# Audio tower of three blocks: half-width strips for the mixes, earlier second half of y, both outputs in one slot

### What is the reference?

```python
h = tok(x, tok_w)                       # softmax over neighbouring pairs of positions
h = h + attn(layernorm(h), ...)         # RWKV-6
h = h + ffn(layernorm(h), ...)          # 8 experts, 512 picked rows each, of 2048 tokens

# attn, B sequences, C = 256 channels, H = 16 heads of K = 16, A = 32, D = 64
sx = shift(x) - x
xxx = x + sx * time_maa_x
m = tanh(xxx @ tm_w1).reshape(B, T, 5, A)
delta = einsum('btfa,fac->btfc', m, tm_w2)
xw, xk, xv, xr, xg = [x + sx * (maa[i] + delta[:, :, i]) for i in range(5)]
r, k, v, g = xr @ Wr, xk @ Wk, xv @ Wv, silu(xg @ Wg)
w = exp(-exp(time_decay + tanh(xw @ td_w1) @ td_w2))
# for every step t:  a = k_t v_t^T;  y_t = r_t (state + u a);  state = w_t state + a
yn = groupnorm(y) * ln_w + ln_b
attn = (yn * g) @ Wo
# ffn: out_e = gelu(x[tok] @ W1[e] + b1) @ W2[e] + b2, weighted and added back at tok
```

### Which lines change?

The three small matrices come from the host laid out in strips: the two of the mixes in three parts of 64 (two factors of 32 each, the last one twice), td_w2 twice over. A projection to 64 rows is done as two matmuls side by side on TensorE's columns, one for each half of the tokens, into the upper and lower 64 partitions of a bank; tanh then reads 128 partitions of half the columns. The next product takes one half of the tokens from the rows of one strip and the other half from the other, in two turns with a semaphore wait between, both chunks' banks being filled together. rk gets its own buffer instead of sharing the mixes'. The host fills what VectorE zeroed before, and fewer DMAs load it. The first kv multiply of each half of the units reads k from SBUF (k_s) instead of from PSUM (k_ps), and the first two scans of a half, instead of the first, read w from SBUF. In the tail, y's second half and what follows are moved to earlier slots, and out1 gets a front bank, in the same slot as out0. Experts, loads of their weights, ScalarE's tables, the experts' layer norm and the scatter have other slots.

```diff
...
-FRONT_SLOT = {"m": 12, "m4": 18, "td": 17, "ww0": 20, "ww1": 20, "v0": 18, "v1": 19, "k0": 21, "k1": 22, "r0": 24, "r1": 25,
+FRONT_SLOT = {"ma": 12, "mb": 13, "mc": 18, "td": 17, "ww0": 20, "ww1": 20, "v0": 18, "v1": 19, "k0": 21, "k1": 22, "r0": 24, "r1": 25,
...
-               (NG - 1, 4): "gelu", (NG - 1, 8): "exp", (NG - 1, 12): "gelu", (NG - 1, 29): "gelu", (NG - 1, 31): "gelu",
-               (NG, 4): "gelu", (NG, 9): "exp", (NG, 11): "gelu", (NG, 28): "exp", (NG, 29): "gelu", (NG + 1, 8): "exp"}
+               (NG - 1, 4): "gelu", (NG - 1, 12): "gelu", (NG - 1, 29): "gelu", (NG - 1, 31): "gelu",
+               (NG, 7): "exp", (NG, 9): "gelu", (NG, 28): "exp", (NG, 29): "gelu", (NG + 1, 7): "exp"}
...
-TAIL_SLOT = {"var1": 9, "out0": 18, "out1": 20}
-TAKE_0, TAKE_1 = 23, 7
-NORM_STEP, AFFINE_STEP, GATE_STEP = (2, 12), (3, 13), (5, 15)
+OUT_SLOT = 11
+TAIL_SLOT, SECOND_OUT = {"var1": 6, "out0": OUT_SLOT}, {"out1": OUT_SLOT}
+TAKE_0, TAKE_1 = 23, 5
+NORM_STEP, AFFINE_STEP, GATE_STEP = (2, 8), (3, 9), (5, 10)
...
-NORM_SLOT = {"mean": 22, "var": 25, "turn0": 28, "turn1": 29, "turn2": 30}
...
-EXPERT_AT = [(n * UNITS + u) for n, u in ((NG - 1, 4), (NG - 1, 13), (NG - 1, 28), (NG, 5), (NG, 11), (NG, 16), (NG, 21), (NG, 26))]
+NORM_SLOT = {"mean": 15, "var": 20, "turn0": 23, "turn1": 24, "turn2": 25}
...
+EXPERT_AT = [(n * UNITS + u) for n, u in ((NG - 1, 3), (NG - 1, 13), (NG - 1, 28), (NG, 8), (NG, 13), (NG, 18), (NG, 22), (NG, 26))]
...
-LOAD_AT = {(1, 3): 0, (1, 13): 1, (1, 23): 2, (3, 1): 3}
-SCATTER_SLOT = {6: (0, 1), 10: (2, 3, 4), 14: (5, 6, 7)}
+LOAD_AT = {(1, 3): 0, (1, 13): 1, (1, 23): 2, (2, 31): 3}
+SCATTER_SLOT = {2: (0, 1), 5: (2,), 7: (3, 4, 5), 13: (6, 7)}
...
+        if kind == "front" and tail is not None:
+            uses += [(n, slot, 3, use, tail) for use, slot in SECOND_OUT.items()]
...
     return u % BATCH * (K // BATCH) + u % K // BATCH
 
 
-def lora_rows(f):
-
-    first = f * LORA if f < NMIX - 1 else (f - 1) * LORA
-    return slice(first, first + LORA)
+LORA_STRIPS = ((0, 2), (1, 3), (4, 4))
+
+
+def lora_part(f):
+
+    return next((part, strips.index(f)) for part, strips in enumerate(LORA_STRIPS) if f in strips)
 
 
 def wait(eng, sem, value):
...
 
         w_tok, w_r, w_k, w_v, w_g, w_o = (sb(n, [P, NC, C]) for n in ("w_tok", "w_r", "w_k", "w_v", "w_g", "w_o"))
-        tm_w1 = sb("tm_w1", [P, NC, NMIX * LORA])
-        tm_w2 = sb("tm_w2", [P, NMIX, C])
-        td_w1 = sb("td_w1", [P, NC, P])
+        tm_w1 = sb("tm_w1", [P, NC, len(LORA_STRIPS) * DW])
...
-        m_buf = sb("m_buf", [P, 3 * GT])
-        m_a, m_b, td_h = (m_buf[:, n * GT:(n + 1) * GT] for n in range(3))
+        m_parts = sb("m_parts", [P, len(LORA_STRIPS), GT // 2])
+        td_h = sb("td_h", [P, GT // 2])
         mixed = sb("mixed", [P, 3, NC, GT])
-        rk = m_buf[:, 0:NC * GT].rearrange("p (c n) -> p c n", n=GT)
+        rk = sb("rk", [P, NC, GT])
         w_s = sb("w_s", [P, NC, GB, T])
         k_s = sb("k_s", [P, NC, GT])
         r_s = sb("r_s", [P, 2, NC, GB, T])
...
-        SMALL = 1 + NMIX + 2 + 4
+        SMALL = 4 + 4
 
         def x_f(f):
             return mixed[:, MIX_PART[f]]
...
             load_square(sp, tm_w1, "tm_w1", small_ready)
-            sp.wait_ge(zeroed, PADS)
-            for f in range(NMIX):
-                sp.dma_start(tm_w2[lora_rows(f), f, :], d["tm_w2"][f * LORA:(f + 1) * LORA, :]).then_inc(small_ready, 16)
-            sp.dma_start(td_w1[:, :, 0:DW], d["td_w1"].rearrange("(c p) n -> p c n", p=P)).then_inc(small_ready, 16)
-            sp.dma_start(td_w2[0:DW, :], d["td_w2"]).then_inc(small_ready, 16)
+            load_square(sp, tm_w2, "tm_w2", small_ready)
+            load_square(sp, td_w1, "td_w1", small_ready)
+            sp.dma_start(td_w2[:], d["td_w2"]).then_inc(small_ready, 16)
             load_square(sp, w_k, "Wk", big_ready)
             load_square(sp, w_r, "Wr", big_ready)
             sp.dma_start(slots[:], d["slots"]).then_inc(biases_ready, 16)
...
                     .then_inc(fill, 1)
+
+            pairs = count(1)
+
+            def dense_halves(use, g, weights, moving):
+
+                bank, _, fill, _ = place(use, g)
+                free(pe, use, g)
+                half = cols(g) // 2
+                for i in range(NC):
+                    for h in range(2):
+                        last = nc.tensor.matmul(bank[h * DW:(h + 1) * DW, 0:half], weights(i),
+                                                moving(i)[:, h * half:(h + 1) * half], start=(i == 0), stop=(i == NC - 1))
+                last.then_inc(fill, 1)
+
+            def paired(name, g, weights, moving, height, first):
+
+                half = cols(g) // 2
+                for c in range(NC):
+                    free(pe, f"{name}{c}", g)
+                for turn in range(2):
+                    for c in range(NC):
+                        bank, _, fill, _ = place(f"{name}{c}", g)
+                        h = (c + turn) % 2
+                        rows = slice(h * DW + first, h * DW + first + height)
+                        nc.tensor.matmul(bank[:, h * half:(h + 1) * half], weights[rows, c * P:(c + 1) * P],
+                                         moving[rows, 0:half], start=True, stop=True)                             .then_inc(fill if turn else strips_done, 1)
+                    if turn == 0:
+
+                        pe.wait_ge(strips_done, NC * next(pairs))
 
             def choose_rows():
 
...
+                if use in SECOND_OUT:
+                    tail_use(use, g)
+                    return
                 chunk = int(use[-1]) if use[-1].isdigit() else 0
...
                     dense(use, g, lambda i: mean_w[:], lambda i: sq_xxx[:, i, :])
-                elif use in ("m", "m4"):
-                    if g == 0 and use == "m":
+                elif use in M_USES:
+                    if g == 0 and use == "ma":
                         pe.wait_ge(small_ready, 16 * SMALL)
                     wait(pe, xxx_ready, (g + 1) * NC)
-                    first = 0 if use == "m" else LORA
-                    dense(use, g, lambda i: tm_w1[:, i, first:first + P], lambda i: sq_xxx[:, i, :])
+                    first = M_USES.index(use) * DW
+                    dense_halves(use, g, lambda i: tm_w1[:, i, first:first + DW], lambda i: sq_xxx[:, i, :])
                 elif use.startswith("delta"):
-                    f = int(use[-2])
-                    was_read(pe, "m" if f < NMIX - 1 else "m4", g)
-                    single(use, g, tm_w2[:, f, out], m_a if f < NMIX - 1 else m_b)
+
+                    if chunk == 0:
+                        f = int(use[-2])
+                        part, strip = lora_part(f)
+                        was_read(pe, M_USES[part], g)
+                        paired(f"delta{f}", g, tm_w2[:, part, :], m_parts[:, part, :], LORA, strip * LORA)
                 elif use == "td":
                     wait(pe, xf_added[0], g + 1)
-                    dense(use, g, lambda i: td_w1[:, i, :], lambda i: x_f(0)[:, i, :])
+                    dense_halves(use, g, lambda i: td_w1[:, i, :], lambda i: x_f(0)[:, i, :])
                 elif use in ("ww0", "ww1"):
-                    was_read(pe, "td", g)
-                    single(use, g, td_w2[:, out], td_h)
+                    if chunk == 0:
+                        was_read(pe, "td", g)
+                        paired("ww", g, td_w2, td_h, DW, 0)
                 else:
                     f, weight = {"k": (1, w_k), "v": (2, w_v), "r": (3, w_r), "g": (4, w_g)}[use[0]]
                     wait(pe, xf_added[f], g + 1)
...
         def _(dve):
-            nc.vector.memset(tm_w2[:], 0.0).then_inc(zeroed, 1)
-            nc.vector.memset(td_w1[:], 0.0).then_inc(zeroed, 1)
-            nc.vector.memset(td_w2[:], 0.0).then_inc(zeroed, 1)
             nc.vector.memset(mean_w[:], 1.0 / C).then_inc(made, 1)
             nc.vector.memset(eps4[:], 4 * EPS).then_inc(made, 1)
             nc.vector.memset(eps1[:], EPS).then_inc(made, 1)
...
                 wait(dve, scanned, count + PAIR - KV_RING * PAIR)
-                wait(dve, k_placed, g * NC + u // K + 1)
-                keys = k_ps[:, 0:cols(g)].unsqueeze(1).to_broadcast([P, PAIR, cols(g)])
+                c = u // K
+                if u % K == 0:
+
+                    was_read(dve, f"k{c}", g)
+                    keys = k_s[:, c, 0:cols(g)]
+                else:
+                    wait(dve, k_placed, g * NC + c + 1)
+                    keys = k_ps[:, 0:cols(g)]
+                keys = keys.unsqueeze(1).to_broadcast([P, PAIR, cols(g)])
                 at = count % VREP_RING
                 nc.vector.tensor_tensor(kv[:, count // PAIR % KV_RING, :, 0:cols(g)], vrep[:, at:at + PAIR, 0:cols(g)],
                                         keys, ALU.mult).then_inc(kv_ready, PAIR)
                     wait(dve, decay_ready, g * NC + NC)
                 wait(dve, kv_ready, g * UNITS + u + 1)
```

(55 more changed lines are left out.)

### Where does the old version spend its time?

One profiled execution on the slowest core, in us unless ns is written; L12 is line 12 of the kernel. 1 busy time (PEld: TensorE's weight loads), 2 busy tenths in 40 slices (PEclk: granted clock), 3 DMA queues, 4 the chain that ended last, 5 costly groups with the idle time before them and its releaser, 6 DMA issues. The chain is left out here.

```text
span 409.5 us, 4401 instructions; the slowest of 8 cores (394.2 to 409.5 us)
## 1 busy us (share of the span) xinstructions
PE 345.0 (84%) x1286; PEld 175.5 (43%) x1286; DVE 328.0 (80%) x392; ACT 142.2 (35%) x246; POOL 225.6 (55%) x198
## 2 busy tenths in 40 slices
PE   4798999775999887589975886999999689969993
PEld 4543443211333221124422353564465468657571
DVE  2777819799987999999599998896799795598722
ACT  1141252151033434323243445513375315221630
POOL 3000028356895995599476755796488538545200
PEclk9878888765788876699996999899999888998999
DMA  6803075539557353455342836628757969999002
GB/s 143 204 8 101 13 176 140 158 105 286 134 150 198 108 148 100 115 186 151 101 111 64 249 91 189 204 76 278 192 136 182 302 168 283 191 320 316 4 0 84
DMA packets 32842, 63.11 MB, mean 154 GB/s; under 512 B 4144, under 2 KB 27696, under 8 KB 32816
## 3 DMA queue, kind: packets, MB, share of 16 engines
q1 hardware_dynamic: 21568, 35.46, 32.0%
q10 hardware_dynamic: 11248, 27.34, 22.8%
HBM read 58.67 MB, written 4.12 MB: 153 GB/s over the span
## 5 line engine op out<-in xcount | busy, mean ns | idle before, releaser
L1052 POOL TENSOR_TENSOR rs<-r_s,state 128x500 f32<-128x500 f32 x128 | 152.5, 1207 | 63.4 <-DVE state L863 58.9
L863 DVE TENSOR_TENSOR_SCAN state<-w_ps,kv 128x500 f32<-128x500 f32 x120 | 139.5, 1181 | 0.0
L848 DVE TENSOR_TENSOR kv<-vrep,k_ps 128x1000 f32<-128x1000 f32 x64 | 74.9, 1171 | 16.6 <-ACT k_ps L1112 7.3
L441 POOL TENSOR_TENSOR mixed<-mixed,xn 128x500 f32<-128x500 f32 x34 | 41.3, 1234 | 75.4 <-DVE mixed L966 75.3
L712 PE MATMUL y_ps<-rs,value_sum 128*32 128x500 f32 x256 | 39.5, 697 | 6.7 <-DVE y L881 5.5
L543 PE MATMUL front<-m_buf,tm_w 128*128 128x500 f32 x80 | 42.3, 667 | 2.0 <-ACT m_buf L1233 2.0
L966 DVE SCALAR_TENSOR_TENSOR mixed<-front,params,sx 128x500 f32<-128x500 f32 x40 | 28.1, 727 | 17.0 <-PE front L543 16.9
L609 PE MATMUL front<-x_got,weights 128*128 128x104 f32 x256 | 33.9, 292 | 6.0 <-DMA weights<-in_W 3.2
L609 PEld LDWEIGHTS front<-x_got,weights 128*128 128x128 f32 x256 | 32.3, 205 | 13.6 <-issue 9.1
L535 PE MATMUL front<-ahead_buf,mean_w 128*128 128x500 f32 x32 | 22.6, 846 | 14.2 <-ACT ahead_buf L1294 7.5
L1168 ACT ACT_TABLE_LOAD x25 | 32.1, 1283 | 5.1 <-issue 2.2
(11 more groups left out here) (129 smaller groups left out, 455.5 us busy)
## 6 DMA issues: line engine op xcount, KB each, us to landing
vrep<-v_rows SPq DMA_DIRECT2D x128, 250.0 KB, 4.0
weights<-in_W ACTq DMA_DIRECT2D x32, 512.0 KB, 10.1
ahead_buf<-in_x ACTq DMA_DIRECT2D x3, 1000.0 KB, 5.6
v_rows<-v_f ACTq DMA_DIRECT2D x8, 250.0 KB, 4.5
ahead_buf<-lists ACTq DMA_DIRECT2D x6, 298.0 KB, 14.2
out<-h_res ACTq DMA_DIRECT2D x3, 500.0 KB, 2.8
ahead_buf<-in_x SPq DMA_DIRECT2D x1, 1000.0 KB, 9.0
xn<-lists ACTq DMA_DIRECT2D x1, 298.0 KB, 16.7
```

The lines of the kernel that those rows point to most:

```text
L441: last = engine.tensor_tensor(by_seq(x_f(f)[:, c, 0:cols(g)]), by_seq(x_f(f)[:, c, 0:cols(g)]), xn[:, c, 0:SIZES[g], 1:T + 1], ALU.add)
L848: nc.vector.tensor_tensor(kv[:, count // PAIR % KV_RING, :, 0:cols(g)], vrep[:, at:at + PAIR, 0:cols(g)], keys, ALU.mult).then_inc(kv_read ...
L863: nc.vector.tensor_tensor_scan(state[:, u % RING, 1:cols(g) + 1], w, kv[:, (g * UNITS + u) // PAIR % KV_RING, u % PAIR, 0:cols(g)], 0.0, A ...
L1052: nc.gpsimd.tensor_tensor(rs[:, (g * UNITS + u) % RS_RING, 0:cols(g)], r, state[:, u % RING, 0:cols(g)], ALU.mult) \
```

### How long did it take before?

| | |
|---|---|
| time, median of 3 runs (lowest, highest) | 412.65 us (408.35, 415.76) |
| the profiled execution's own time | 411.31 us |
| its span, slowest core (all cores) | 409.5 us (394.2 to 409.5) |
| TensorE busy / VectorE / GpSimd / ScalarE | 345.0 / 328.0 / 225.6 / 142.2 us |
| mean granted TensorE clock, that core | 0.871 |

### What was expected?

VectorE was taken to set the pace in the walks, 47 to 52 us busy in each 56 us, with TensorE close behind. Sum: 412.65 - 10 - 2 - 1 + 3 = 402.65, rounded to 403 us, range 396 to 411.

### Did it help?

The kernel now needs 2.0% more time.

The change made the kernel slower: 417.76 us median (415.61 to 421.32, 10 runs) against 412.81 us (407.59 to 416.27, 10 runs) of the kernel before on the same chip, ratio 1.0203 with a 95% interval of 1.0126 to 1.0281: slower beyond the noise, though not surely by 2%. The profiled execution took 418.26 us, with spans of 404.9 to 416.4 us on the eight cores.

What follows compares the result with a forecast made beforehand.

Steps and rivals of the forecast that it cites:

- The last weights are asked for two slots later, 3 us lost: Behind the last scan: the last expert's weights, 16.00 us on the chain, are requested two slots later; estimated 3 us lost.
- The strongest way to the other side: DMA engines leave a gap, last weights land 6 us late, VectorE waits only move: about 416 us; over 2% slower: 0.04.
- The first pair's reads from SBUF end the k_ps wait of 7.3 us: VectorE in the walks: its 7.3 us wait for k_ps goes, since the first pair reads SBUF.
- Both outputs in one slot end most of the outputs' wait, 8 of 11.7 us: VectorE in the walks: 8 of its 11.7 us wait for outputs goes, since both come long before the add.
- A third of the mixes' wait, 5.6 of 16.9 us: VectorE in the walks: of its 16.9 us wait for the mixes' products, a third, 5.6 us, goes.
- half of 21 us: VectorE in the walks: of 21 us of waits removed, half comes back as other waits, so 10 us are left.
- The mixes' strips save TensorE 3 us a group, 2 us of which show in the end: TensorE's mixes: overlapping strips about halve their time, some 3 us a group less; estimated 2 us shows in the end.
- Behind the last scan 1 us gained: In the tail: an output no longer waits 1.93 us for the other's bank, y's end queues behind scatters; 1 us gained.

### Why was the prediction wrong?

The main cause of the slowdown is the order of TensorE's work in two slots that experts now share. The change moved experts 3 to 6 from slots 5, 11, 16, 21 to 8, 13, 18, 22 and left expert 7 in slot 26. An expert's second layer comes four slots after its first, so expert 5's second layer fell behind expert 6's first layer, which waits for its own weights, and the buffer for expert 7's weights was freed, and they were asked for, 17 us later on average of the eight cores (368 us instead of 351 us); expert 6's second layer fell behind expert 7's first in the same way. With nothing but the older expert put first in those slots, the changed kernel took 409.8 us, ratio to before 1.0003, instead of 1.0203; and the kernel before with nothing but the new expert slots (and one table load moved by a slot) took 417.9 us against 410.2 us, a ratio of 1.019 from one execution. What is not settled is how much of it the late request makes and how much the late second layer.

Point by point:

- *The last weights are asked for two slots later, 3 us lost.* This is the step that turned the outcome: it alone makes the kernel slower than before. The row of the chain (16.00 us of DMA for weights) was read for its length, and the shift was counted in slots, from the numbers alone. The request does not go out in its slot: it stands behind what stands ahead of it on TensorE, and that was a wait for other weights. The term measured 8 us (1.0203 against 1.0003), where two to three slots without a shared slot cost nothing (0.9986 with the old slots, 1.0003 with the new ones in the other order). The strongest way to the other side had the last weights late by 6 us, the kernel at 416 us and a gap on the DMA engines. The gap came (0.51 busy from 361.5 to 374 us where it had been 0.95), TensorE started on the last weights 6.6 us later on average (373.9 us instead of 367.3 us), and the kernel took 417.8 us; but slower by over 2% was given a chance of 4%, and the cause of the late request, a second layer queued behind another expert's wait, was not seen.
- *The first pair's reads from SBUF end the k_ps wait of 7.3 us.* The wait went, and no price was set against it. With both inputs in SBUF VectorE's scans took 1508 ns on average against 1182 ns, the multiplies 1418 ns against 1169 ns, an estimate of 8 x 0.33 + 8 x 0.25 = 4.6 us of VectorE for the eight new scans and eight new multiplies (its busy time grew by 4.0 us, from 328.0 to 332.0 us), and GpSimd's 128 multiplies grew by 14.6 us. Reading PSUM again brought the ratio from 1.0003 to 0.9935 in the kernel with the older expert put first and from 1.0203 to 1.0112 in the changed one: the sum had a gain here, and the runs show a loss of about 3 us. The Trainium skill, "SBUF — State Buffer", section "Who interferes with whom", says that "a DVE instruction with two SBUF inputs contends with a GpSimd instruction that reads SBUF"; its section "Summary: rules for kernel authors" adds that the second one to issue is blocked until the first has finished. The traces agree: such a scan took 1.17 us where it started 0.15 us ahead of GpSimd's multiply, which then took 2.06 us, and 1.72 us where it started 0.49 us behind a GpSimd instruction; GpSimd's mean multiply is 1324 ns with the new reads and 1221 ns without.
- *Both outputs in one slot end most of the outputs' wait, 8 of 11.7 us.* Right: 3.7 us are left. *A third of the mixes' wait, 5.6 of 16.9 us:* 12.8 us are left, 4.1 won. But the step from there to time, half of 21 us, failed, and in size this is the largest miss: of the 10 us that were counted on in the walks, and 2 more from TensorE, nothing came. The last scan started at 371.6 us on average instead of 370.1 us. Without the new SBUF reads, and with the older expert put first, it started at 365.9 us; so some 4 us of the 10 were there, and the reads took them back.
- *The mixes' strips save TensorE 3 us a group, 2 us of which show in the end.* The saving was about right, 42.3 us became 28.0 us, 3.6 us a group; TensorE as a whole fell from 345.0 to 323.3 us, with a mean granted clock of 0.895 instead of 0.871, and what the clock gave was not taken apart. None of it is seen in the length of the walks; after the change VectorE has 47 to 56 us of work in every stretch of 56 us between 56 and 280 us.
- *Behind the last scan 1 us gained.* Not so: even with the older expert put first, the mean stretch from the start of the last scan to the end is 34.4 us against 30.1 us. Why it stays 4 us longer was not taken apart. With the old expert slots in the changed kernel it is 31.4 us, which would point to where the expert work lies and not to y's new slots, but the last scan starts later there (372.8 us against 369.3 us), so the end comes no sooner.

What is left of the change with the older expert put first and the reads from PSUM back is worth 0.65%: 406.5 us, ratio 0.9935 (0.9900 to 0.9969).

### What carries over to other kernels?

A slot number says when an instruction may go, the order on its in-order engine says when it does: before a step is moved, list what will stand ahead of it on its engine, and ask whether any of that waits for a DMA. A request that frees or fills a buffer belongs ahead of every wait for an earlier request; here two slots later cost nothing that could be measured, two shared slots cost 2%, and one shared slot in the kernel before, behind a wait of only 2.15 us, cost nothing either (0.9985). And a wait taken away by reading SBUF instead of PSUM has to be set against the other engine that reads SBUF at the same time.

### What did the runs show of the hardware?

A VectorE scan with both inputs in SBUF and a GpSimd instruction that ran into it held each other up, and the one that came later paid. A scan that started 0.15 us ahead of GpSimd's multiply took 1.17 us and the multiply 2.06 us; a scan that started 0.49 us behind a GpSimd instruction took 1.72 us, and the longest took 2.14 us. The 112 scans that read w from PSUM took 1.17 to 1.20 us each, whatever GpSimd did.

The sixteen records of half a first layer took 2.03 us at a granted clock of 1.00 (2.4 GHz) and 3.74 us right after TensorE had stood idle for 11.45 us, in a stretch (361.5 to 369.7 us) whose mean granted clock was 0.69, between the levels of 1.2 and 2.4 GHz. The length of the wait alone does not tell which it will be. In the kernel before with the new expert slots they took 2.03 us after a wait of 2.07 us, with TensorE busy for 9.18 of the 9.60 us ahead of the wait; in the kernel before with one shared slot they took 3.74 us at a clock of 0.50 (1.2 GHz) after a wait of 2.15 us, with TensorE busy for 2.68 of the last 7.00 us. So the wait of 11.45 us cost more than its own length, and the one of 2.07 us did not.

Two strips of rows side by side brought the mixes' products from 42.3 to 28.0 us of TensorE's time, a factor of 1.5, with a semaphore wait in the middle of each pair and a mean granted clock that rose from 0.871 to 0.895.
